# Another order of the taps, GpSimd's products tied to the scans, and matmuls of zeros in the attention layers

## What was changed

The ring of MB has 6 buffers and not 4. The order of hats and gathers on TensorE changes, with gathers in pairs; ScalarE's copies and Relus of the taps change places; VectorE makes the low half of tap 1, which GpSimd made. GpSimd's gate products each wait for the end of a certain scan. In both attention layers TensorE multiplies zeros: one (layer 2) or two (layer 3) matmuls of 512 columns ahead of the first transposes, and one between the two images' transposes. Some waits change places without another effect on what is waited for.

```diff
--- before.py
+++ after.py
@@ -28,7 +28,7 @@
 STEPS = 6
 DXZ = 18
 DA_RING = 8
-M_RING = 4
+M_RING = 6
 TURNED = 7
 
 
@@ -333,9 +333,8 @@
                 pool.tensor_tensor(HS[HALF:P, t, :], AB[HALF:P, c % 3, n:n + L], HS[HALF:P, t, :], ALU.subtract)\
                     .then_inc(lo_ready, 1)
 
-            for t in taps_of(1):
-                pool.wait_ge(lo_ready, t)
-                low_half(1, t)
+            pool.wait_ge(lo_ready, 2)
+            low_half(1, 2)
             for c in range(2, CHUNKS):
                 t = taps_of(c)
                 pool.wait_ge(lo_ready, t.start)
@@ -390,24 +389,32 @@
             pool.wait_ge(ld_att, 16)
             pool.tensor_scalar(FW[:, FW_V:FW_V + HALF], ATT[:, A_WV:A_WV + HALF], 1.0, 1.0, ALU.mult, ALU.mult).then_inc(wv_ready, 1)
 
+            def after_scan(n):
+
+                pool.wait_ge(scan_ready, n + 1)
+
             pool.wait_ge(ill_ready, 1)
+            after_scan(4)
             pool.tensor_scalar(OM[:, :], TH[:, :], -0.5, 0.5, ALU.mult, ALU.add).then_inc(om_ready, 1)
+            pool.tensor_scalar(E0[:, :], TH[:, :], 0.5, 0.5, ALU.mult, ALU.add).then_inc(e0_ready, 1)
+            after_scan(5)
             pool.wait_ge(om_ready, 1)
             pool.wait_ge(sz_ready, 1)
             pool.tensor_tensor(SZO[:, :], SZ[:, :], OM[:, :], ALU.mult).then_inc(szo_ready, 1)
-            pool.wait_ge(szo_ready, 1)
-            pool.tensor_scalar(SZB[:, :], SZO[:, :], col(LNB), 1.0, ALU.mult, ALU.mult).then_inc(gates_ready, 1)
-            pool.tensor_scalar(E0[:, :], TH[:, :], 0.5, 0.5, ALU.mult, ALU.add).then_inc(e0_ready, 1)
+            after_scan(6)
             pool.wait_ge(mdt_ready, 1)
             pool.wait_ge(xm_ready, 1)
             pool.tensor_tensor(U[:, NG, :], DT[:, 2, :], XM[:, :], ALU.mult).then_inc(um_ready, 1)
-            pool.wait_ge(gates_ready, 1)
+            after_scan(7)
+            pool.wait_ge(szo_ready, 1)
+            pool.tensor_scalar(SZB[:, :], SZO[:, :], col(LNB), 1.0, ALU.mult, ALU.mult).then_inc(gates_ready, 1)
             pool.tensor_scalar(SZG[:, :], SZO[:, :], col(LNG), 1.0, ALU.mult, ALU.mult).then_inc(gates_ready, 1)
+            after_scan(8)
             pool.wait_ge(szm_ready, 1)
             pool.wait_ge(e0_ready, 1)
             pool.wait_ge(gates_ready, 2)
             pool.tensor_tensor(SZME[:, :], SZM[:, :], E0[:, :], ALU.mult).then_inc(gates_ready, 1)
-
+            after_scan(9)
             pool.wait_ge(ysc_ready, 1)
             pool.wait_ge(gates_ready, 3)
             pool.tensor_tensor(XMG[:, :], YSC[:, :], SZG[:, :], ALU.mult).then_inc(xmg_ready, 1)
@@ -551,26 +558,28 @@
             hats(2)
             hats(3)
             positions(4)
+            hats(4)
             pe.wait_ge(z_ready, 2)
-            for t in range(K2):
-                if t < TURNED:
-                    gather(t)
-                else:
-                    gather_direct(t)
-                if t == TURNED:
-
-                    pe.wait_ge(ld_wide, 16)
-                    pe.wait_ge(yg_ready, 1)
-                    pe.matmul(bank(B_X1)[:, 0:L], WIDE[:, W_SUMCH, :], YG[:, :], start=False, stop=False, skip_group_check=True)
-                if 3 < t + 3 < K2 - 1:
-                    hats(t + 3)
-                if t + 4 == K2 - 1:
-
-                    pe.wait_ge(hi_ready, K2)
-                    pe.wait_ge(lo_ready, K2)
-                    x_hats(K2 - 1)
-                if t == TURNED - 1:
-                    y_hats(K2 - 1)
+            gather(0)
+            gather(1)
+            hats(5)
+            hats(6)
+            gather(2)
+            gather(3)
+            hats(7)
+            pe.wait_ge(lo_ready, K2)
+            pe.wait_ge(hi_ready, K2)
+            x_hats(8)
+            gather(4)
+            gather(5)
+            gather(6)
+            y_hats(8)
+            gather_direct(7)
+
+            pe.wait_ge(yg_ready, 1)
+            pe.wait_ge(ld_wide, 16)
+            pe.matmul(bank(B_X1)[:, 0:L], WIDE[:, W_SUMCH, :], YG[:, :], start=False, stop=False, skip_group_check=True)
+            gather_direct(8)
 
             step_weights()
             keep_warm(1)
@@ -796,7 +805,10 @@
                 mm.then_inc(v_done, 1)
 
 
+                keep_warm(1 + a, B_WARM_ATT)
                 for b in range(NB):
+                    if b:
+                        keep_warm(1, B_PT[1][0])
                     for ch in range(NC2):
                         if (b, ch) == (NB - 1, 0):
 
@@ -872,25 +884,26 @@
                            ACT.Copy).then_inc(zl_ready, 1)
             keep_x(0)
             distances(2)
+            whole_hats(2)
             keep_x(1)
-            whole_hats(2)
             keep_x(2)
             distances(3)
-            keep_products(0)
             keep_x(3)
             whole_hats(3)
+            keep_x(4)
+            keep_products(0)
             distances(4)
-            keep_x(4)
+            keep_x(5)
             whole_hats(4)
-            for t in range(5, K2):
+            for t in range(6, K2):
                 keep_x(t)
 
             act.wait_ge(gather_done, TURNED)
             act.activation(YG[:, :], bank(B_GATHER)[:, 0:L], ACT.Copy).then_inc(yg_ready, 1)
 
+            act.wait_ge(gather_done, K2)
             act.wait_ge(pads_zero, 2)
             act.wait_ge(bn_ready, 4)
-            act.wait_ge(gather_done, K2)
             for h in range(SH):
                 rows = slice(HALF * h, HALF * h + HALF)
                 act.activation(X1P[rows, 1 - h:1 - h + HH, 1:1 + WW],
@@ -1066,15 +1079,14 @@
                 dve.tensor_scalar(AB[:, c, 0:n], AB[:, c, 0:n], HATS, HATS, ALU.min, ALU.subtract).then_inc(minus_hat, 1)
                 dve.wait_ge(minus_hat, c + 1)
                 dve.tensor_copy(HS[:, t.start:t.stop, :], part).then_inc(hi_ready, len(t))
-                if c == 0:
-                    dve.wait_ge(hi_ready, t.stop)
-                    dve.tensor_tensor(HS[HALF:P, t.start:t.start + 1, :], part[HALF:P, 0:1], HS[HALF:P, t.start:t.start + 1, :],
-                                      ALU.subtract).then_inc(lo_ready, 1)
+                dve.wait_ge(hi_ready, t.stop)
+                dve.tensor_tensor(HS[HALF:P, t.start:t.start + 1, :], part[HALF:P, 0:1], HS[HALF:P, t.start:t.start + 1, :],
+                                  ALU.subtract).then_inc(lo_ready, 1)
 
 
             for t in range(K2):
+                dve.wait_ge(wx_ready, t + 1)
                 dve.wait_ge(yhat_done, t + 1)
-                dve.wait_ge(wx_ready, t + 1)
                 if t >= M_RING:
                     dve.wait_ge(gather_done, t - M_RING + 1)
                 dve.tensor_tensor(
@@ -1107,12 +1119,12 @@
             def inputs_of(n):
 
                 g, u = unit(n)
-                dve.wait_ge(brep_done, n + 1)
                 if g == 0:
                     dve.wait_ge(u_ready, 1)
-                elif g < NG:
+                dve.wait_ge(brep_done, n + 1)
+                if 0 < g < NG:
                     dve.wait_ge(U_SPREAD[g], SH * 16)
-                else:
+                elif g == NG:
                     dve.wait_ge(um_ready, 1)
                 dve.tensor_tensor(DBX[:, n % 2, :, :], bank(B_B).rearrange("p (s n) -> p s n", s=SU),
                                   scan_order(U[:, g, :], g).unsqueeze(1).to_broadcast([P, SU, L]), ALU.mult).then_inc(dbx_ready, 1)
```

## The computation

```python
# layer 0: deformable 3x3 convolution, batch norm, silu
off = conv2d(x, offset_w) + offset_b
py, px = dy + ky + hh, dx + kx + ww              # a position for each of the 9 taps and 256 pixels
sampled = bilinear_gather(x, py, px)             # four corners, weights from the fractions
y = einsum('ncphw,ocp->nohw', sampled, deform_w)
x = silu(batchnorm(y))
# layer 1: 4-direction selective scan + mamba, gated and added
h = h * exp(dt_t[..., None] * A) + dt_t[..., None] * B_t * x_t[..., None]
y_t = sum(h * C_t, axis=-1)                      # 256 steps, 8 states, 4 directions and one mamba
f_illum = (layernorm(y) * silu(z)) @ out_w.T
f_refl = (y_mamba * silu(z_m)) @ m_out_w.T
E0 = sigmoid(illum_w . x)
x = (1.0 - E0) * f_illum + E0 * f_refl + x
# layers 2 and 3: attention over the 256 pixels
attn = softmax(q.T @ k)                          # layer 2 divides the scores by 256
x = gamma * (v @ attn.T) + x
```

## Baseline

| what | before |
|---|---|
| time, median of 3 runs | 79.84 us (79.81 to 80.4) |
| the profiled execution | 79.89 us, its span on the slowest core 78.1 us |
| TensorE, VectorE, ScalarE, GpSimd busy | 67.0, 56.5, 49.1, 27.4 us |
| product MB, 9 of them | 1.22 us each |
| scan, 10 of them | 1.21 us at least, 1.22 median, 1.75 and 1.66 the longest two |
| products DBX and HC of 128 x 512 | 0.66 and 0.67 us |
| mean granted clock, cores 0 to 7 | 0.964, 1.000, 0.965, 0.966, 0.978, 1.000, 1.000, 0.966 |
| the last 8 matmuls of the attention (L824) in the chain | 2.40 us from 72.88 us |

### One profiled run, no edit

The page is one execution under the profiler, slowest core; times in us unless marked ns, Lnnn a source line. Parts: engine busy times, 40 slices in busy tenths (PEclk is TensorE's granted clock), DMA queues, the critical chain, the costliest instruction groups (busy, mean ns, idle before and its releaser), DMA issues.

```text
span 78.1 us, 1290 instructions; the slowest of 8 cores (77.0 to 78.1 us)
## 1 busy us (share of the span) xinstructions
PE 67.0 (86%) x425; PEld 43.5 (56%) x427; DVE 56.5 (72%) x105; ACT 49.1 (63%) x102; POOL 27.4 (35%) x50
## 2 busy tenths in 40 slices
PE   5999595599999899988998969979989988985950
PEld 2344464445544587755876738767856665654500
DVE  4347768569984196979999999999993497388220
ACT  1569689785650709999899985799440495257100
POOL 7920063668999303250000058492300022005000
PEclk9999999999999999999999999999999999999579
DMA  1779999920000000044341000000000000000001
GB/s 15 211 94 272 321 267 218 193 64 0 0 0 0 0 0 0 17 92 107 73 103 27 0 0 4 0 0 8 0 0 0 0 0 0 0 0 0 0 0 34
DMA packets 2902, 4.14 MB, mean 53 GB/s; under 512 B 880, under 2 KB 2448, under 8 KB 2768
## 3 DMA queue, kind: packets, MB, share of 16 engines
q1 hardware_dynamic: 2704, 4.00, 21.6%
q10 hardware_dynamic: 192, 0.06, 0.4%
HBM read 3.21 MB, written 0.07 MB: 42 GB/s over the span
## 4 chain that ended last, share of the span: by engine, by line
PE 49%; DVE 19%; issue 13%; ACT 6%; DMA 5%; POOL 3%; POOLq 1%; DVEq 0%
PE PSUM L625 6%; PE PSUM L507 5%; DMA COLS<-in_cols 5%; PE PSUM L824 4%; DVE HST L1131 4%; PE PSUM L476 3%; PE PSUM L467 3%; PE PSUM L781 3%; PE PSUM L603 3%; PE PSUM L495 3%; DVE MN L1174 2%; PE PSUM L806 2%; DVE DBX L1117 2%; PE PSUM L585 2%; DVE HC L1142 2%
## 5 line engine op out<-in xcount | busy, mean ns | idle before, releaser
L1080 DVE TENSOR_TENSOR MB<-PSUM,WX 128x1024 f32<-128x1024 f32 x9 | 10.9, 1223 | 3.2 <-ACT WX L858 2.6
L1131 DVE TENSOR_TENSOR_SCAN HST<-DA,DBX 128x512 f32<-128x512 f32 x10 | 13.1, 1312 | 0.0
L625 PE MATMUL PSUM<-HC,WIDE 128*128 128x256 f32 x40 | 10.4, 382 | 0.3 <-DVE HC L1147 0.3
L603 PE MATMUL PSUM<-BC,SELBC 128*128 128x256 bf16 x40 | 6.9, 273 | 1.8 <-DVE DBX L1117 0.8
L625 PEld LDWEIGHTS PSUM<-HC,WIDE 128*128 128x128 f32 x40 | 6.9, 190 | 1.4 <-DVE HC L1147 0.7
L333 POOL TENSOR_TENSOR HS<-AB,HS 64x256 f16<-64x256 f32 x8 | 5.2, 671 | 6.2 <-DVE HS L1068 5.9
L858 ACT ACTIVATE WX<-PSUM 128x512 f32<-128x512 f32 x9 | 5.4, 597 | 2.6 <-PE PSUM L467 2.4
L1117 DVE TENSOR_TENSOR DBX<-PSUM,U 128x512 f32<-128x512 f32 x10 | 6.6, 664 | 0.5 <-DVE U L1123 0.5
L418 POOL TENSOR_SCALAR PN<-PB,RC,COLS 128x256 f32<-128x256 f32 x4 | 2.2, 552 | 12.9 <-DVE RC L1180 12.9
L603 PEld LDWEIGHTS PSUM<-BC,SELBC 128*128 128x128 f16 x40 | 3.2, 97 | 5.4 <-issue 1.6
L1142 DVE TENSOR_TENSOR HC<-HST,PSUM 128x512 f32<-128x512 f32 x9 | 6.1, 673 | 0.0
(11 more groups left out here) (197 smaller groups left out, 147.7 us busy)
## 6 DMA issues: line engine op xcount, KB each, us to landing
WIDE<-in_wide SPq DMA_DIRECT2D x1, 1216.0 KB, 10.1
SMALLW<-in_small SPq DMA_DIRECT2D x1, 416.0 KB, 12.0
DTG<-DT SPq DMA_DIRECT2D x6, 64.0 KB, 2.1
U<-UP SPq DMA_DIRECT2D x6, 64.0 KB, 2.1
SELBC<-in_selbc SPq DMA_DIRECT2D x1, 256.0 KB, 11.7
FIRST<-in_first SPq DMA_DIRECT2D x1, 252.0 KB, 3.4
SELXY<-in_selxy SPq DMA_DIRECT2D x1, 192.0 KB, 5.0
SELPH<-in_selph SPq DMA_DIRECT2D x1, 192.0 KB, 5.7
```

The costliest lines, as they stand in the source:

```text
L603: mm = pe.matmul(bank(to)[:, j * L:(j + 1) * L], SELBC[:, SJ * t + SU * u + j, :], scan_order(BC[:, g, :], g), start=True, stop=True)
L625: mm = pe.matmul(to, WIDE[:, W_SUMC if g < NG else W_SUMH, :], scan_order(HC[:, n % 2, j, :], g), start=(n == 0 and j == 0), stop=last)
L1080: dve.tensor_tensor(MB[:, t % M_RING, :, :], bank(HAT_BANKS[t % 2] + 1, 2).rearrange("p (c n) -> p c n", c=NC2), WX[:, t % 2, :].unsqueeze ...
L1131: dve.tensor_tensor_scan(HST[:, i, :, :].rearrange("p s n -> p (s n)"), DA[:, n % DA_RING, :, :].rearrange("p s n -> p (s n)"), DBX[:, i, ...
```

## Forecast, written ahead of the run

The prediction took TensorE to bound the taps and VectorE to be full in the scans; 79.84 + 0.5 (taps) - 0.5 (scans) - 0.6 (clock) + 0.1 (transposes) = 79.3, with possible tap slip 79.4 us, range 78.4 to 80.3.

## Timing with the edit

Faster: a run takes 1.3% less time than it did.

The changed kernel takes 78.94 us (78.54 to 79.03, 4 runs) beside 79.83 us (79.58 to 80.4, 4 runs) of the kernel before; the ratio is 0.987 with a 95% interval of 0.982 to 0.992.

The account below looks back on a forecast made before the run.

Parts of the forecast that it names:

- The clock in the attention layers: Attention layers: zero matmuls fill waits of 0.3 to 0.8 us; holding the clock on most cores returns 0.6 us of the slowest.
- delayed transposes: Attention layers: the zero matmuls delay transposes, costing about 0.1 us of the 0.6 us given back.
- Terms that add up: Whole kernel: taps, scans, clock and transpose delay simply summed, 79.84 + 0.5 - 0.5 - 0.6 + 0.1 = 79.3 us.
- The scans, 0.5 us: Scans: VectorE is full; GpSimd products begun at ends of scans miss them, and about 0.5 us reaches the end.
- freed 1.0 us of VectorE: Scans: those slowed to 1.75 and 1.66 us by GpSimd products return to 1.22, freeing 1.0 us of VectorE.
- let TensorE swallow half: Scans: TensorE idled only 0.28 us before the last sum of states, so about 0.5 of 1.0 us reaches the end.
- The taps, 0.5 us longer: Taps: later copy, gathers and Relu outweigh about 0.5 us saved by pairing gathers and fewer returns to hats; net 0.5 us longer.
- ScalarE's copy of Z comes later and holds up the first gathers: Taps: image 0's product copy moves from 13.77 to about 15.8 us, so first gathers begin near 16.4, not 15.44 us.
- the last chunk's Relu 1.0 us late and hats 7 with it: Taps: the last Relu moves from 17.37 to about 18.4 us; GpSimd's halves, hats 7 and the last y hats follow.
- That TensorE bounds the taps: Taps: TensorE bounds the kernel there, hardly resting from 15.4 us on.
- a slip of 0.1 on top: Taps: they may slip a little more than 0.5 us, which moves the forecast from 79.3 to 79.4 us.
- The forecast's way to slower: Whole kernel: the clock falls anyway, fillers each hold up a transpose by 0.1 us, taps lose 0.8 us; 80.7 us.

## Looking back

### Why the prediction was right, and where it was not

The forecast was 79.4 us in a range of 78.4 to 80.3, with "within 1%" the likeliest at 0.51; 78.94 us came, a ratio of 0.987, inside the range but on the side of faster by over 1%, which had 0.36 (the interval, 0.982 to 0.992, reaches over that border). The main cause of the measured gain is that the matmuls of zeros keep TensorE at 2.4 GHz to the end, where before it fell to 1.2 GHz on some cores; the shorter scans pay only once the clock holds. Four times show it: the kernel before 79.77 us (79.83 in the first set), with the zero matmuls alone 79.44, with the other changes alone 80.1, with both 78.94.

- **The clock in the attention layers, 0.6 us gained less 0.1 for delayed transposes.** The mechanism was right. The zero matmuls took the number of cores whose clock fell to 1.2 GHz in layer 3 from 1.7 of 8 per execution (3.5 in the changed kernel without them) to none. The size was off both ways. Alone they gave 0.33 us, since one profiled execution, with its slowest core at 78.1 us, stood for a median of 77.85, and at full clock it is 77.6. In the changed kernel they gave 1.16 us (1.4 by the ratios), because without them more cores fell, also ones that start late and so end last. The 0.1 us for delayed transposes was nothing: layer 3 takes 6.66 us at full clock with and without them.
- **Terms that add up.** This was the step that failed. The prediction took the gain in the scans as 0.5 us whatever the clock did. With GpSimd's last product held back until the last scan was over, and nothing else changed, the scans were 0.44 us shorter on every core and the time did not fall (79.94 against 79.77 us), because the clock fell on 4.7 of 8 cores instead of 1.7. That product held back together with the zero matmuls alone was not run. Why more of them fall when the stage ahead is shorter is not settled: no run isolates it. It isn't simply early or late arrival. In the profiled execution of the kernel before, the five cores that fell copied their second queries Q at 67.14 to 67.36 us and the three that held at 67.50 to 67.98; with that product held back, the six that fell did it at 67.30 to 67.69 us and the two that held at 66.68 and 66.89.
- **The scans, 0.5 us.** They gained 0.54. That products begun at scan ends miss the scans held, except for E0, which still made one 1.41 us long. But the forecast freed 1.0 us of VectorE and let TensorE swallow half. VectorE in fact won 0.34 us at the sixth scan and lost 0.24 of it ahead of the ninth. A core of the kernel before whose sixth scan took 1.22 us by itself bears it out: its ninth was 0.37 us late and its scans only 0.10 us shorter in all. That the ninth waits for ScalarE's decays of the Mamba units is read from the timelines, not tried: on that core and in the changed kernel it starts 1.00 us after the first of the four, which take 0.4 us each. What reached the end was the last scan, 0.44 of 0.54 us with that product alone moved. TensorE swallowed nothing of it: the rest is lost ahead of the ninth scan, and not at TensorE as the forecast had it.
- **The taps, 0.5 us longer.** They are 0.21 us longer. That ScalarE's copy of Z comes later and holds up the first gathers held: they waited 0.77 us for it and began 0.57 us later, counted from the first distances, where the forecast had 1.0. With the copy put earlier again the taps were 0.1 us longer still, because the Relu behind it then came late. The forecast had the last chunk's Relu 1.0 us late and hats 7 with it; the Relu is 0.57 us late, and hats 7 are 0.13 us early, since one gather fewer stands ahead of them. The part that held is the third gather ahead of the last y hats, 0.43 us. That TensorE bounds the taps did not hold: it waited 0.77 us for ScalarE and 0.81 for GpSimd. What the ring of 6 buffers does was not tried by itself.
- **A term that was missed.** From the first X1P to the first scan the kernel gained 0.13 us, with the taps' part alone as well. The first DBX started 0.53 us after VectorE's product U ended before, and at once after, where its two waits stand in the other order. Which edit does it was not tried by itself.

With the clock held, 79.44 us less 0.54 and 0.13 and plus 0.21 us is 78.98 us, and 78.94 us was measured, nearer than the intervals of about 0.4 us either way can promise. Counted like this, the nearness of the predicted 79.4 us is in part luck. The taps were sized 0.29 us too long, with a slip of 0.1 on top, and a gain of 0.13 was missed; the clock's term, 0.5 us net against 0.33 measured, was too large and cancels some of that.

The forecast's way to slower, 80.7 us, doesn't say what becomes of the scans' 0.5 us: with it, 79.84 + 0.8 - 0.5 and 0.1 us for each of the five matmuls of zeros give 80.64.

### What to carry to other kernels

Where TensorE waits in turns with other engines near the end of a kernel, read the granted clock core by core and over many executions before pricing anything: a few matmuls of zeros in waits that exist anyway were free here and held it, and three in the last layer were enough. Price a schedule change and a clock change together, not one by one: shorter scans gave nothing while the clock could still fall (79.94 against 79.77 us), and with it held the scans, the taps and the way between them together gave 0.5 us (78.94 against 79.44). A wait that a trace names is worth moving only if what follows it does not wait for another engine.

### What the runs showed of the hardware

- TensorE's granted clock fell to 1.2 GHz from about 72 us on although no wait in layer 3 was longer than 0.84 us. The Trainium skill, "TensorE: Matmul & The Clock Gate", section "What's actually happening", says that a monitor gates the array's clock by how busy it has been of late. The runs agree: with matmuls of zeros in layer 3 no core fell in 22 executions of four kernels. TensorE's busy time from 70 to 72 us alone doesn't tell which core falls: 0.83 us on a core that fell and 0.79 on one that held in the kernel before; 1.16 on one that fell and 0.79 on one that held in the changed kernel without these matmuls.
- A fall can be short: cores with a mean of 0.978 came back to full clock near the end (the mean clock of core 4 of the kernel before is 0.50 from 72 to 75 us and 0.85 from 75 to 76), too late to matter.
- A scan with a GpSimd product running at its start took 1.75, 1.66 or 1.41 us instead of 1.22. The delay can fall on the product: one recorded 0.03 us ahead of its scan took 1.77 us instead of 0.73, and the scan 1.22. Products DBX and HC beside a GpSimd product stayed at 0.66 and 0.67 us. The Trainium skill, "SBUF — State Buffer", section "SBUF: two separate sides", says that VectorE and GpSimd share a pair of ports under a lock for a whole instruction, and that a VectorE instruction with two inputs in SBUF needs it. The trace agrees: the scan reads DA and DBX from SBUF, while DBX and HC each read one input from PSUM.
